# One pool of eight PSUM banks for a two-layer attention kernel, with new orders of its steps

**Profiler page.** The page is one execution under the profiler, slowest core; times in us unless marked ns, Lnnn a source line. Parts: engine busy times, 40 slices in busy tenths (PEclk is TensorE's granted clock), DMA queues, the critical chain, the costliest instruction groups (busy, mean ns, idle before and its releaser), DMA issues.

```text
span 2168.2 us, 45818 instructions
## 1 busy us (share of the span) xinstructions
PE 2093.0 (97%) x15502; PEld 1385.3 (64%) x15502; DVE 1660.3 (77%) x5875; ACT 1238.1 (57%) x2562; POOL 752.6 (35%) x1068
## 2 busy tenths in 40 slices
PE   6999999999999999999999999999999999999888
PEld 4676765757566676765757566676765757566554
DVE  7597786868878697786868878697786868878454
ACT  2546466574656646466574656646466574656634
POOL 3624243351424424243351424424243351424400
PEclk8999999999999999999999999999999999999989
DMA  5221222102122021222102122021212102122000
GB/s 163 58 64 27 67 49 58 46 20 72 39 65 49 22 72 27 67 48 59 44 20 72 39 66 48 23 72 27 72 44 60 44 20 72 39 61 50 3 11 7
DMA packets 86025, 106.52 MB, mean 49 GB/s; under 512 B 13728, under 2 KB 44192, under 8 KB 85664
## 3 DMA queue, kind: packets, MB, share of 16 engines
q1 hardware_dynamic: 84176, 101.31, 19.2%
q10 hardware_dynamic: 1616, 2.28, 0.3%
HBM read 13.36 MB, written 4.19 MB: 8 GB/s over the span
## 4 chain that ended last, share of the span: by engine, by line
PE 75%; DVE 11%; ACT 5%; issue 5%; SPq 3%; DMA 2%; DVEq 0%; POOL 0%; ACTq 0%; PEldq 0%; POOLq 0%
PE bank L1079 12%; PE bank L1028 8%; PE bank L993 7%; PE bank L1029 6%; PE bank L1181 6%; PE bank L1131 5%; PE bank L1006 3%; PE bank L1043 3%; PE bank L912 3%; DVE bank L787 3%; PE bank L914 2%; PE bank L913 2%; PE bank L1064 2%; ACT probs L569 2%; PE bank L1093 2%
## 5 line engine op out<-in xcount | busy, mean ns | idle before, releaser
L787 DVE CUSTOM_DVE_ANT_0 bank<-bank,res,s_null 128x384 f32<-128x384 f32 (+3 forms) x1024 | 519.3, 552 | 47.1 <-PE bank L993 41.3
L787 DVE CUSTOM_DVE_ANT_0 bank<-bank,res 128x512 f32<-128x512 f32 (+3 forms) x1024 | 469.3, 525 | 66.0 <-PE bank L1006 63.3
L557 ACT ACTIVATE probs<-bank 128x384 f32<-128x384 f32 (+1 forms) x768 | 365.9, 532 | 193.5 <-PE bank L1029 191.0
L569 ACT ACTIVATE probs<-bank 128x384 f32<-128x384 f32 (+1 forms) x768 | 340.3, 536 | 92.9 <-PE bank L1043 91.0
L446 POOL TENSOR_SCALAR_AFFINE_SELECT probs<-probs 128x256 f32<-128x256 f32 x512 | 196.0, 411 | 524.3 <-ACT probs L557 496.6
L1028 PE MATMUL bank<-q_two,k_lead 128*128 128x256 f32 (+2 forms) x1024 | 331.2, 339 | 2.4 <-DMA q_max<-max_t 1.6
L1079 PE MATMUL bank<-probs,v 128*64 128x512 f32 (+3 forms) x2048 | 328.4, 444 | 1.8 <-POOL probs L446 1.7
L993 PE MATMUL bank<-k_lead,q_two 128*128 128x256 f32 (+2 forms) x1024 | 294.2, 355 | 23.3 <-DMA q_max<-q_max 5.8
L1029 PE MATMUL bank<-q_max,k_rest 128*128 128x256 f32 (+2 forms) x1024 | 312.3, 323 | 0.0
L787 DVE DVE_READ_ACCUMULATOR2_ANT rowmax<- 128x1 f32 x2048 | 287.5, 140 | 0.4
L459 POOL TENSOR_TENSOR key_sum<-key_sum,probs 128x512 f32<-128x512 f32 (+1 forms) x256 | 258.0, 1008 | 20.1
(11 more groups left out here) (152 smaller groups left out, 3178.1 us busy)
## 6 DMA issues: line engine op xcount, KB each, us to landing
q_two<-q_max SPq DMA_DIRECT2D x256, 128.0 KB, 2.3
q_two<-q_rest SPq DMA_DIRECT2D x256, 128.0 KB, 2.3
q_max<-q_max SPq DMA_DIRECT2D x128, 128.0 KB, 2.3
x_t<-x_dram SPq DMA_DIRECT2D x32, 256.0 KB, 3.0
q_max<-max_t SPq DMA_DIRECT2D x256, 4.0 KB
out<-x_t SPq DMA_DIRECT2D x16, 256.0 KB, 2.5
q_st<-max_t SPq DMA_DIRECT2D x128, 8.0 KB
probs<-stg_dram SPq DMA_DIRECT2D x1, 1536.0 KB, 12.7
```

The lines of the kernel that those rows point to most:

```text
L557: nc.scalar.activation(probs[0][:, h % GH, a:b], ps[:, 0:b - a], ACT.Exp, scale=float(D0) ** -0.5).then_inc(drained(stp), 1)
L569: nc.scalar.activation(probs[1][:, j, a:b], ps[:, 0:b - a], ACT.Exp, scale=float(D1) ** -0.5).then_inc(drained(name), 1)
L787: last = v.tensor_tensor_reduce(ps[:, at:at + w], ps[:, at:at + w], R("maskq")[:, T - w:T], 1.0, s_null[:, h, qb:qb + 1] if layer == 0 els ...
```

**Timings so far.**

| | us |
|---|---|
| median of three runs | 2168.31 |
| the profiled execution's own time | 2169.93 |
| span of its profile | 2168.2 |
| TensorE matmuls busy | 2093.0 (97%) |
| TensorE weight loads busy | 1385.3 (64%) |
| VectorE busy | 1660.3 (77%) |
| ScalarE busy | 1238.1 (57%) |
| GpSimd busy | 752.6 (35%) |
| mean granted TensorE clock | 0.991 |

**Reference program.**

```python
xn = _layernorm(x)
s = _L0_attn_ref(xn, ...)   # 16 heads of 64, one shared K=V head plus a null key, causal
g = _silu(_L0_ffn_ref(xn, ...))   # silu(gate) * up, 384 hidden, int8 weights
x = x + s * g
xn = _layernorm(x)
s = _L1_attn_ref(xn, ...)   # 16 heads of 8, causal, with biases
g = _silu(_L1_ffn_ref(xn, ...))   # 64 small networks of 16 hidden units each
x = x + s * g
```

**Patch.**

`den` and `out0` take the bank that the list gives them, as all other steps do, so that in the trips they share the eight banks with the rest. The orders of the steps and the banks in `FIRST` and `BOTH` are new; in `LAST` the bank of `out0` is written out as 7 and the first warming step has 20 products instead of 18. The steps themselves and their numbers are the same. `prep0.2+`, `sm.0.0.2+` are no longer in the part of the list that runs ahead of the next trip.

```diff
 FIRST = steps("""
-    ln.0 nx.0 cut.0 xt.0:0 cut.2 kv:1 prep0.0:2 prep0.1:3 vs:4 prep0.2:5 sm.0.0.0:6 sm.0.0.1:0 sm.0.1.0:1 sm.0.1.1:2
...
+    ln.0 nx.0 cut.0 xt.0:0 cut.2 kv:1 prep0.0:2 prep0.1:3 vs:4 sm.0.0.0:5 sm.0.0.1:6 sm.0.1.0:0 sm.0.1.1:1 prep0.2:4
...
+    prep0.5:0 av0.0.1 av0.1.0:4 sm.0.8.0:2 sm.0.8.1:1 sm.0.8.2:3 av0.1.1 sm.0.9.0:0 sm.0.9.1:6 sm.0.9.2:5 den.0:7
...
 BOTH = steps("""
-    lt:0 gate.0:1 prep0.3:6 sm.0.2.0:2 up.0:3 rt:5 sm.0.3.0:1 gate.1:6 norm.0:0 norm.1:4 up.1:2 norm.2:1 sm.0.2.1:5
-    norm.3:3 sm.0.1.2:0 out0.0 sm.0.3.1:6 sm.0.2.2:2 out0.1 sm.0.3.2:1 norm.4:4 out0.2 norm.5:5 out0.3 max.0.0
-    gate.2:0 mt.0.0:3 norm.6:2 norm.7:1 out0.4 sm.0.4.0:5 sm.0.5.0:4 out0.5 sm.0.6.0:0 out0.6 sm.0.4.1:1 sm.0.7.0:5
-    out0.7 ln.1 st.0.0.0:2 st.0.1.0:1 st.0.0.1:3 st.0.1.1:0 up.2:4 sm.0.4.2:5 st.0.0.2:3 st.0.1.2:2 sm.0.5.1:6 nx.1
-    st.0.2.0:0 sm.0.6.1:1 st.0.3.0:3 st.0.2.1:2 prep0.4:4 sm.0.7.1:6 sm.0.5.2:2 xt.1:0 sm.0.6.2:5 down:3 prep1.0:26
-    sm.0.7.2:1 st.0.3.1:4 st.0.2.2:0 s1:3 av0.0.0:2 sm.1.0.0:5641 max.0.1 av0.0.1 ex.0:0 sm.0.8.0:5 st.0.3.2:3 ex.1:2
-    mt.0.1:6 ex.2:0 sm.0.8.1:4 ex.3:3 v1:1 prep0.5:5 sm.1.0.1:0462 con.0:3 av0.1.0:1 ex.4:5 den.0 sm.1.0.2:3405
-    st.0.4.0:6 ex.5:2 st.0.5.0:3 sm.0.8.2:6 sm.0.9.0:4 st.0.4.1:0 sm.0.9.1:5 st.0.5.1:2 mt.1.0:6 sm.0.10.0:0 ex.6:4
-    sm.0.10.1:3 ex.7:2 sm.0.9.2:6 prep1.1:54 st.0.4.2:0 sm.0.10.2:2 st.0.5.2:6 prep0.6:3 av0.1.1 sm.0.11.0:0
-    st.0.6.0:5 sm.1.1.0:6412 st.0.7.0:3 st.0.6.1:0 av0.2.0:5 st.1.0.0:0436 sm.0.11.1:1 sm.0.11.2:2 av0.2.1
-    sm.1.1.1:0314 max.0.2 st.0.7.1:2 st.0.6.2:6 st.0.7.2:5 sm.0.12.0:6 st.1.0.1:2035 con.1:1 mt.0.2:2 prep0.7:4
-    sm.0.12.1:0 st.1.0.2:3651 av0.3.0:2 sm.1.1.2:4063 prep1.2:51 sm.0.13.0:0 av0.3.1 mt.1.1:5 av1.0.0:4 sm.1.2.0:6321
-    av1.0.1 den.1 sm.1.2.1:0465 st.0.8.0:3 st.0.9.0:2 st.0.8.1:1 st.0.9.1:0 st.0.8.2:3 st.0.9.2:4 sm.0.14.0:1
-    st.0.10.0:0 sm.0.13.1:2 st.1.1.0:3456 sm.0.12.2:0 sm.0.15.0:1 st.0.11.0:2 sm.0.13.2:0 sm.0.14.1:3 st.0.10.1:4
-    sm.0.15.1:5 ffo:0 st.1.1.1:1632 av0.4.0:5 sm.1.2.2:1604 st.0.11.1:3 st.0.10.2:2 st.0.11.2:1 st.1.1.2:2630
-    sm.0.14.2:1 prep1.3:42 sm.0.15.2:3 av0.4.1 av0.5.0:6 mt.1.2:4 av1.1.0:0 max.0.3 mt.0.3:5 sm.1.3.0:1234 ln.0+
-    av1.1.1 den.2 st.1.2.0:5120 av0.5.1 sm.1.3.1:4315 st.0.12.0:2 st.0.13.0:0 st.0.12.1:6 st.0.13.1:4 st.0.12.2:2
-    st.0.13.2:0 st.0.14.0:3 st.0.15.0:6 sm.1.3.2:0425 st.0.14.1:1 st.0.15.1:3 st.0.14.2:6 st.0.15.2:1 st.1.2.1:4320
-    av0.6.0:6 nx.0+ mt.1.3:4 st.1.2.2:1253 av0.6.1 xt.0+:2 av1.2.0:1 av1.2.1 st.1.3.0:2340 av0.7.0:5 st.1.3.1:6132
-    av0.7.1 st.1.3.2:4061 prep0.0+:3 kv+:5 av1.3.0:2 av1.3.1 vs+:6 tr.0:2 tr.1:4 tr.2:3 tr.3:5 prep0.1+:1 sm.0.0.0+:4
-    prep0.2+:0 att:5 sm.0.1.0+:2 sm.0.0.1+:1 sm.0.0.2+:3 proj:5 den.3 sm.0.1.1+:4 denc
+    lt:1 gate.0:5 prep0.2:7 up.0:4 rt:3 sm.0.0.2:2 sm.0.2.0:6 prep0.3:0 gate.1:1 norm.0:5 norm.1:7 norm.2:4 norm.3:2
+    up.1:3 norm.4:6 gate.2:0 norm.5:1 out0.0:5 sm.0.1.2:7 sm.0.2.1:4 out0.1 sm.0.3.0:2 sm.0.2.2:3 out0.2 sm.0.3.1:6
+    out0.3 sm.0.3.2:0 norm.6:1 max.0.0 norm.7:7 out0.4 sm.0.4.0:4 up.2:2 out0.5 mt.0.0:3 sm.0.5.0:6 sm.0.4.1:0 out0.6
+    sm.0.6.0:1 out0.7 ln.1 sm.0.5.1:7 down:4 nx.1 sm.0.4.2:2 st.0.0.0:3 st.0.1.0:0 sm.0.7.0:6 sm.0.5.2:1 sm.0.6.1:5
+    st.0.0.1:3 st.0.1.1:7 st.0.0.2:0 st.0.1.2:4 st.0.2.0:3 st.0.3.0:7 xt.1:0 prep0.4:4 st.0.2.1:2 sm.0.6.2:3
+    st.0.3.1:6 st.0.2.2:7 sm.0.7.1:1 prep1.0:50 sm.0.7.2:2 st.0.3.2:6 prep0.5:4 s1:7 av0.0.0:3 sm.1.0.0:1560 av0.0.1
+    av0.1.0:2 max.0.1 mt.0.1:4 sm.1.0.1:7153 av0.1.1 den.0:6 sm.1.0.2:0471 ex.0:2 v1:5 ex.1:3 ex.2:0 ex.3:2 sm.0.8.0:4
+    st.0.4.0:7 st.0.5.0:1 sm.0.9.0:3 sm.0.8.1:0 st.0.4.1:5 sm.0.9.1:2 con.0:4 mt.1.0:7 ex.4:3 sm.0.10.0:1 sm.0.11.0:5
+    st.0.5.1:0 st.0.4.2:4 sm.0.8.2:2 ex.5:7 ex.6:3 st.0.5.2:1 sm.0.9.2:0 sm.0.10.1:4 ex.7:5 sm.0.10.2:7 sm.0.11.1:2
+    prep1.1:03 st.1.0.0:1457 av0.2.0:2 sm.0.11.2:0 av0.2.1 sm.1.1.0:1340 st.0.6.0:5 st.0.7.0:7 max.0.2 prep0.6:2
+    st.1.0.1:1537 con.1:4 st.0.6.1:0 sm.1.1.1:1523 st.0.7.1:7 st.0.6.2:4 st.0.7.2:0 prep0.7:7 st.1.0.2:1450 av0.3.0:2
+    sm.1.1.2:3147 prep1.2:50 av0.3.1 mt.1.1:3 mt.0.2:1 av1.0.0:4 sm.0.12.0:7 sm.1.2.0:5203 av1.0.1 den.1 sm.0.13.0:1
+    sm.0.14.0:7 st.1.1.0:5420 sm.0.12.1:3 sm.0.12.2:1 sm.0.13.1:5 st.0.8.0:7 st.0.9.0:4 sm.1.2.1:2301 st.0.8.1:7
+    st.0.9.1:5 st.0.8.2:4 st.0.9.2:7 st.0.10.0:2 st.0.11.0:5 st.0.10.1:4 sm.0.15.0:3 st.0.11.1:7 st.1.1.1:0251
+    sm.0.14.1:4 sm.0.13.2:7 st.0.10.2:3 sm.0.15.1:0 ffo:2 sm.0.14.2:5 st.1.1.2:4173 av0.4.0:0 sm.1.2.2:2451 prep1.3:73
+    sm.0.15.2:2 max.0.3 st.0.11.2:4 av0.4.1 mt.1.2:5 av1.1.0:1 sm.1.3.0:7430 mt.0.3:2 av1.1.1 av0.5.0:5 st.1.2.0:7413
+    av0.5.1 st.1.2.1:0274 ln.0+ den.2 st.1.2.2:1350 st.0.12.0:2 nx.0+ sm.1.3.1:7413 st.0.13.0:5 st.0.12.1:0
+    st.0.13.1:2 st.0.12.2:7 av1.2.0:5 sm.1.3.2:0427 st.0.13.2:1 st.0.14.0:3 av1.2.1 mt.1.3:0 st.0.15.0:4 st.0.14.1:1
+    st.0.15.1:2 st.0.14.2:3 st.0.15.2:7 xt.0+:5 av0.6.0:0 st.1.3.0:4123 av0.6.1 st.1.3.1:7541 av0.7.0:2 prep0.0+:3
+    st.1.3.2:0754 kv+:1 prep0.1+:3 av1.3.0:0 av1.3.1 av0.7.1 tr.0:7 tr.1:5 tr.2:4 tr.3:1 vs+:3 sm.0.0.0+:0 sm.0.0.1+:2
+    sm.0.1.0+:7 sm.0.1.1+:5 att:4 den.3 proj:0 denc
 """)
...
 LAST = steps("""
-    lt:4 rt:3 norm.0:1 norm.1:2 norm.2:5 norm.3:6 norm.4:0 out0.0 norm.5:4 out0.1 norm.6:3 out0.2 norm.7:1 out0.3
-    out0.4 out0.5 out0.6 out0.7 ln.1 nx.1 warm.18.0 xt.1:2 warm.6.1 prep1.0:56 v1:0 s1:4 warm.2.2 sm.1.0.0:3125
+    lt:4 rt:3 norm.0:1 norm.1:2 norm.2:5 norm.3:6 norm.4:0 out0.0:7 norm.5:4 out0.1 norm.6:3 out0.2 norm.7:1 out0.3
+    out0.4 out0.5 out0.6 out0.7 ln.1 nx.1 warm.20.0 xt.1:2 warm.6.1 prep1.0:56 v1:0 s1:4 warm.2.2 sm.1.0.0:3125
...
                 names = [stp[:2]] if stp[2] == 0 else []
             else:
                 names = [] if kind in ("ln", "nx", "max", "denc", "cut", "null", "warm") else [stp]
-            for name, b in zip(names, (SUMS,) if kind in ("den", "out0") else home):
+            for name, b in zip(names, home):
                 self.unit[name, i] = (b, uses[b])
                 uses[b] += 1
```

More of the change, by code:

```diff
@@ new lines @@
+    sm.0.0.2:5 sm.0.2.0:6 sm.0.2.1:3 sm.0.1.2:1 sm.0.3.0:4 sm.0.2.2:2 prep0.3:0 sm.0.3.1:3 sm.0.3.2:5 max.0.0
+    sm.0.4.0:4 mt.0.0:3 sm.0.4.1:0 cut.1 sm.0.5.0:5 null sm.0.5.1:2 st.0.0.0:4 st.0.1.0:0 st.0.0.1:1 sm.0.6.0:3
+    st.0.1.1:4 sm.0.6.1:5 st.0.0.2:6 st.0.1.2:4 sm.0.4.2:3 sm.0.5.2:2 st.0.2.0:1 sm.0.6.2:6 st.0.3.0:5 sm.0.7.0:3
+    sm.0.7.1:2 st.0.2.1:1 sm.0.7.2:0 prep0.4:5 max.0.1 st.0.3.1:6 st.0.2.2:4 mt.0.1:1 av0.0.0:3 cut.3 st.0.3.2:4
+    prep0.5:0 av0.0.1 av0.1.0:4 sm.0.8.0:2 sm.0.8.1:1 sm.0.8.2:3 av0.1.1 sm.0.9.0:0 sm.0.9.1:6 sm.0.9.2:5 den.0:7
@@ new lines @@
+    st.0.4.0:3 st.0.5.0:1 st.0.4.1:0 st.0.5.1:4 st.0.4.2:2 st.0.5.2:6 prep0.6:5 st.0.6.0:3 sm.0.10.0:4 st.0.7.0:6
+    sm.0.10.1:0 av0.2.0:1 st.0.6.1:6 st.0.7.1:3 sm.0.10.2:0 sm.0.11.0:5 sm.0.11.1:4 st.0.6.2:2 sm.0.11.2:0 st.0.7.2:3
+    gate.0:6 av0.2.1 max.0.2 av0.3.0:3 mt.0.2:0 sm.0.12.0:6 up.0:1 sm.0.12.1:4 sm.0.13.0:5 sm.0.12.2:0 prep0.7:2
+    sm.0.13.1:6 av0.3.1 den.1 st.0.8.0:2 st.0.9.0:3 ln.0+ st.0.8.1:6 sm.0.13.2:5 st.0.9.1:4 st.0.8.2:1 st.0.9.2:0
+    st.0.10.0:4 st.0.11.0:1 sm.0.14.0:0 st.0.10.1:5 sm.0.14.1:3 sm.0.15.0:6 av0.4.0:4 sm.0.14.2:1 sm.0.15.1:0
@@ L109 @@
+    sm.0.15.2:5 st.0.11.1:6 st.0.10.2:3 gate.1:1 st.0.11.2:6 up.1:0 gate.2:3 max.0.3 mt.0.3:6 av0.4.1 av0.5.0:5 up.2:6
+    av0.5.1 den.2 st.0.12.0:3 st.0.13.0:5 st.0.12.1:4 st.0.13.1:1 nx.0+ st.0.12.2:2 st.0.13.2:3 st.0.14.0:4
+    st.0.15.0:2 xt.0+:3 st.0.14.1:5 down:1 st.0.15.1:6 av0.6.0:3 st.0.14.2:4 st.0.15.2:5 prep0.0+:1 kv+:6 av0.6.1
+    av0.7.0:1 prep0.1+:2 av0.7.1 vs+:3 sm.0.0.0+:1 sm.0.1.0+:5 sm.0.0.1+:0 den.3 denc sm.0.1.1+:3
 """)
 BOTH = steps("""
-    lt:0 gate.0:1 prep0.3:6 sm.0.2.0:2 up.0:3 rt:5 sm.0.3.0:1 gate.1:6 norm.0:0 norm.1:4 up.1:2 norm.2:1 sm.0.2.1:5
```

**Effect.** The kernel now needs 1.2% less time.

The changed kernel takes 2144.3 us (median of four runs, 2142.14 to 2145.12), against 2168.2 us before (median of four runs): a ratio of 0.9884, 95% interval 0.9873 to 0.9896, or 24 us less. The profiled executions have spans of 2142.2 and 2168.2 us.

What follows compares the result with a forecast made beforehand. The prediction took TensorE to set the time. Gains of 0.45, 0.2, 0.2 and 0.1 us less 0.25 made about 0.7 us a trip, times 15 is 10 us: 2168.3 - 10 gives 2158 us, range 2136 to 2176.

Steps and rivals of the forecast that it cites:

- TensorE sets the time: Middle stretch: TensorE busy 1462.66 of 1486.00 us; waits can give back about 31 us over fifteen trips, unless stalls hide.
- Stalls may hide in what is counted as busy: Up or gate products: second matmul after 0.32 us instead of 0.23 where product kind changes; 34 changes against 35, nearly nothing gained.
- small waits for banks gone: Small waits for banks in each trip would disappear, giving 0.1 us a trip.
- The eighth bank is free to others only a quarter of the trip: Free between last output sum and first denominator product, and around the denominators' transposes; otherwise the sums hold one bank.
- The named waits give 0.7 us a trip: Net of the new order's effects on named waits and small bank waits: about 0.7 us a trip, 10 us over 15.
- The copy-DMA wait for head 10's queries: Head 10's first scores: prep0.5 further ahead of sm.0.10.0 takes away most of 5.2 us in eleven trips, 0.45 each.
- The wait ahead of the reciprocals' transposes: Between lt and rt: three products instead of four lengthen this wait by about 0.25 us a trip.
- More cover for the reciprocals before `norm.0`: Ahead of norm.0: the reciprocals now have more cover, giving 0.2 us a trip.
- `proj` behind `den.3` would cover the copy of the denominators: After den.3: placing proj there covers the copy of the denominators, giving 0.2 us a trip.
- Nothing certain from the first trip: First trip: no certain gain, so the forecast took only 15 times the saving of a trip.
- The way to the other side: sm.0.4.0 some 15 us behind prep0.2, out0 taking a late-drained common bank: new 1 us wait each trip, 2178 us.

Runs made afterwards that it cites:

- the better dealing: Against the kernel before: same step order and seven banks plus one, BOTH's banks dealt by the finer search, which times each bank's first product; 2153.1 us (0.9925).

**Why the prediction missed the size.**

The prediction was 2158 us, 10 us less than before; the time is 2144.3, 24 us less. The direction was right and the time lies inside the range of 2136 to 2176, but the waits that the sum was made of gave nothing.

The main cause of the gain is that TensorE waits less for PSUM banks that are released too late, in waits so short that the profile counts them as busy. What shows it is the dealing of the banks, that is, which bank each step is given: with the old order of steps and the old division (seven banks for all, one for the denominators and output sums), new bank numbers in the repeated trip took the kernel from 2169.8 to 2153.1 us, 16.7 us, of which 15.3 lie in the repeated trips of the profiled executions. The new order of the steps on top of that took it to 2147.7 (5.4 us, of which 2.8 in the repeated trips), and letting the sums join a pool of eight to 2142.9, or 2144.3 with the change's own dealing (4.8 or 3.4 us).

- *TensorE sets the time, and its idle time bounds what waits can give back at 31 us.* TensorE was and is 97% busy. But the bound was taken from idle time, and most of the gain came out of busy time: TensorE's busy time fell from 2093.0 to 2075.5 us with the same products (but for two more that only warm the engine), its idle time by 8.5 us. With the new bank numbers alone its busy time fell to 2081.3, 11.7 of the 15.7 us between those spans. The Trainium skill, "Perfetto Trace Analysis", section "Tensor Engine Instruction (MATMUL, LD_WEIGHTS)", says that the end of a TensorE instruction is estimated, not observed. This trace agrees: products of 256 columns are drawn 0.28 us long where the next starts 0.12 us later and where it starts 0.39 us later, ahead of the scores `st.1.1.2`, and no idle time is printed for their row there.
- *Stalls may hide in what is counted as busy; they come where the kind of product changes, and as the new order has about as many changes, they give nearly nothing.* This is the step that failed. The stall that it was read from is of that kind: in the third gate product, behind an output sum, the second matmul comes 0.32 us behind the first instead of 0.23, its bank had been free for 1.1 us, and with the better dealing it is still 0.31. Ahead of `prep1.2`, which follows small products, 0.32 us remain too. But these are not the only ones. In the kernel before, 39 of the 270 bank uses of a trip got their bank less than 0.2 us before their first product (from the semaphore updates, averaged over twelve trips); with the better dealing of the same order 29, in the changed kernel 26. The prediction never asked when each bank was released, and so gave the new bank numbers, the largest part of the change, 0.1 us a trip ("small waits for banks gone"). The dealing alone brought the mean trip from 129.9 to 128.9 us.
- *The eighth bank is free to others only a quarter of the trip.* Right: in the kernel before, the sums hold a bank from 8 to 21 and from 43 to 130 us of the trip. It is worth something all the same, 4.6 us with the old order (2153.1 to 2148.5) and 4.8 with the new. With the new order the steps that start sooner lie in its free stretches, at 7, 24 and 38 us into the trip. The Trainium skill, "Perfetto Trace Analysis", section "Matmul Optimizations", advises using all eight banks; the runs agree that eight are faster than seven.
- *The named waits give 0.7 us a trip.* The copy-DMA wait for head 10's queries went, 5.2 us in eleven trips, as forecast. The wait ahead of the reciprocals' transposes grew by 1.6 us, less than the 0.25 a trip forecast. More cover for the reciprocals before `norm.0`, put at 0.2, gave nothing against the kernel before, where `norm.0` starts 0.23 us behind the product ahead of it, as in the changed kernel. It is worth something only once the bank waits ahead of it are gone: with the better dealing that distance is 0.64 us in the old order and 0.23 in the new. That `proj` behind `den.3` would cover the copy of the denominators was wrong, and the wait of `lt` grew from 2.0 to 7.6 us in eleven trips. `proj` reads `att_t`, which is the same buffer as `den_s`, the copy's target, so ScalarE must wait until `proj` has read it: its copy started at 1009.24 us behind 2.10 us of waiting for `proj`'s products (line 1211), while `den.3` had ended at 1007.50. Before, with `proj` ahead of `den.3`, the copy started 0.24 us behind the end of `den.3` (1021.68 and 1021.92). So the named waits as a whole gave nothing: 18.2 us before, 17.9 after.
- *Nothing certain from the first trip.* The first trip is 3.4 us shorter in the profiled executions. Its share isn't settled: with one and the same list for it, the start of the second trip lay at 114.0, 113.1 and 112.6 us in three kernels.
- *The way to the other side*, a new wait of 1 us in each trip, did not arise; the largest that is new is the 0.5 us at `lt`. (Added to the forecast of 2158, such a wait gives 2173 us, not the 2178 stated.)

What stays open: the dealing of the changed kernel was not taken back alone, since its old numbers belong to another order, and so its gain can't be divided between its bank numbers and its eighth bank. The two do the same work, and what each is worth depends on the other. With a first, coarser dealing in the old order (by a search that took all banks of a step to be needed at its start), the new numbers gave 6.3 us and the eighth bank on top of them 15.1 (2163.6 to 2148.5); with the finer dealing of seven banks the numbers gave 16.7 and the eighth bank 4.6. The finer dealing was not run with eight banks, so that the 4.6 and 4.8 us set a coarser dealing of eight against a finer one of seven. The order is worth 5.4 us on seven banks and 5.6 on eight.

**What to carry to other kernels.**

Where many short products share a few PSUM banks, list for each use of a bank the time from its release to the first product that needs it, and choose the banks so that few of these times are short, counting within a step of several banks from when each is first written. The idle time printed for matmuls did not show such waits here, since they are hidden behind the modelled length of the product before; compare the distances between starts of the same form, and look at the idle time of the weight loads. Before a gain is put down to one more buffer, deal the old number of buffers as well as the new.

**What was not expected of the hardware.**

A product whose bank had been released in time followed its like at 0.12 us (256 columns) and 0.23 us (512 columns). One whose bank came late started some 0.04 us after the semaphore update in the trace, and sometimes the product behind it was late too. In the second gate product, `gate.1`, of the kernel before, the first two matmuls are 0.33 us apart:

```profile
1027.29 0.50 PE L912 MATMUL bank<-x_lead,wgu_lead 128*128 128x512 f32 x1
1027.62 0.39 PE L913 MATMUL bank<-x_lead,wgu_rest 128*128 128x512 f32 x1
```

With the better dealing of the same order, where nothing is late, they are 0.23 us apart, both in the same place behind a score product:

```profile
1017.60 0.39 PE L914 MATMUL bank<-x_lead,wgu_lead 128*128 128x512 f32 x1
1017.83 0.39 PE L915 MATMUL bank<-x_lead,wgu_rest 128*128 128x512 f32 x1
```

The same holds for the third one, `gate.2`, in the new order: 0.34 us with seven banks, where its bank comes late, and 0.23 in the changed kernel. So a late release costs about 0.1 us on top of its lateness in these places. It did not do so everywhere: behind the first mask product of `st.1.1.2`, which is late in the kernel before and not with the better dealing, the matmuls that follow the masks come 0.54 us later in both. Why is not shown.
